# Attention units of 256 queries instead of 512, with the query and key projections in column groups, in one fused transformer layer

### What is the reference?

```python
h = _layernorm(x) * (1 + ca) + sa
q, k, v = h @ Wq, h @ Wk, h @ Wv            # 16, 4 and 4 heads of 16
q, k = _apply_rope(q), _apply_rope(k)
k, v = jnp.repeat(k, 4, axis=2), jnp.repeat(v, 4, axis=2)
attn = softmax(einsum('bshd,bthd->bhst', q, k) / 4)
x = x + ga * (einsum('bhst,bthd->bshd', attn, v).reshape(b, s, 256) @ Wo)
h = _layernorm(x) * (1 + cb) + sb
x = x + gb * (shared_expert(h) + sum_of_top4_of_60_experts(h))
```

### What does the change do?

A unit is now four heads by 256 queries: 16 units of 4 steps, and a step takes two key tiles, one for each exponential. `scores` writes 256 columns a matmul, eight a step. Key heads go from 3 down to 0. The maxima come in 128 slots of two, `LEAD` = 20 slots ahead of the steps, with one slot instead of two in the eight steps of `SHORT`. Within a step the first product with V (`output(n - 1, 0)`) stands in front of the second scores (`scores(n, 1)`) and waits for the first exponential alone.

The projections come in column groups: first the keys and query heads 12 to 15 of rows 0 to 511, then the other queries of those rows, then the keys of rows 512 to 1023; the rest and the values stand between the slots of the lead. VectorE turns and splits heads 12 to 15 and the keys of rows 0 to 511, GpSimd turns the others, ScalarE makes their high parts. The copies of the first half's transposed attention move from ScalarE to VectorE. Of the diff, the parts that order the work:

```diff
-    U = 2 * NG
-    LEAD = NT + 2
-    STEPS = U * NT
-    Q_FILL, O_FILL = [4 * NT + 5], []
-    fills = 4 * LEAD + 1
+    QW = 2 * P
+    U, UT = S // QW * NG, NT // 2
+    STEPS, SLOTS, LEAD = U * UT, 8 * U, 20
+    PAIRS = U // 2
+    SHORT = (5, 9, 17, 25, 33, 41, 49, 57)
+    SLOT_AT, issued = [], LEAD
     for n in range(STEPS):
-        fills += 4 * (n + LEAD < STEPS)
-        if n % NT == NT - 2 and n < STEPS - 2:
+        SLOT_AT.append(range(issued, min(issued + (1 if n in SHORT else 2), SLOTS)))
+        issued = SLOT_AT[-1].stop
...
+    FIRST_B, LAST_B = LEAD - 3, UT * (U - 2) + 2
...
+        def q_unit(u):
+            return NG - 1 - u % NG, u // NG
+        QK = [(0, "K", 3, 1), (0, "Q", 6, 1), (0, "Q", 7, 1), (1, "K", 3, 1), (0, "Q", 4, 2), (0, "K", 2, 1), (1, "K", 2, 1),
+              (0, "K", 0, 2), (0, "Q", 2, 2), (1, "K", 0, 2), (0, "Q", 0, 2), (1, "Q", 6, 2), (1, "Q", 4, 2), (1, "Q", 2, 2), (1, "Q", 0, 2)]
+        QK_BANK = (3, 0, 1, 3, 1, 3, 1, 3, 1, 0, 2, 3, 1, 0, 2)
+        QK_AT = (-1, -1, 0, 3, 5, 6, 8, 11, 12, 13, 14, 15, 16, 18, 19)
+        READY = {2: 2, 4: 3, 8: 5, 12: 6, 16: 8}
+        MOD_AT = (8, 11, 12, 13, 15, 16, 17, 18)
+        def max_part(m):
+            u, i = divmod(m, 8)
+            return u, i % 2, i // 2 % 2, i // 4
...
+            then(turn(1, NH, NH + NG, xhs[:, 1024:1280]))
...
+            turn(0, 8, 12, xhs[:, 1280:1536]).then_inc(s_ropes, 1)
+            turn(0, 0, 8, xhs[:, 1536:2048]).then_inc(s_ropes, 1)
+            low_part(0, 8, 12, 1)
+            low_part(0, 0, 8, 2)
+            pool.wait_ge(s_qkvev, 7)
+            turn(1, 0, NH, xhs[:, 0:1024]).then_inc(s_ropes, 1)
+            minus_max(0)
+            pool.wait_ge(s_split, 2)
+            pool.wait_ge(s_ql, 2)
             repeat_q(0)
-            pool.wait_ge(s_qs, 1)
-            pool.tensor_tensor(q_part(HALVES[1], 1), q1, q_part(HALVES[1], 0), ALU.subtract).then_inc(s_qs, 1)
+            low_part(1, 0, NH, 3)
             repeat_q(1)
...
+                if u >= 2 and u % 2 == 0:
+                    divide(u // 2 - 1)
...
+            def taken(bank, tiles, width, parts):
+                ahead[0] += 1
+                act.wait_ge(s_qkv, ahead[0])
+                src = BANK[bank][:, 0:len(tiles) * width].rearrange("p (t n) -> p t n", n=width)
+                for at, n, i, to in parts:
+                    ins = nc.scalar.activation(qkv[:, tiles[0]:tiles[-1] + 1, to:to + n], src[:, :, at:at + n], ACT.Copy, scale=powf[:, i:i + 1])
                 ins.then_inc(s_qkvev, 1)
...
+            ahead = [0]
+            rows_T1(0)
+            rows_T1(1)
+            act.wait_ge(s_scale, 1)
+            first_q = 12 * HD
+            taken(7, (0, 1), 8 * HD, ((0, 4 * HD, 0, first_q), (4 * HD, 4 * HD, 1, NH * HD)))
+            taken(0, (2, 3), 8 * HD, ((0, 4 * HD, 0, first_q), (4 * HD, 4 * HD, 1, NH * HD)))
+            taken(1, (0, 1), first_q, ((0, first_q, 0, 0),))
+            rows_T1(2)
+            rows_T1(3)
+            taken(2, (2, 3), first_q, ((0, first_q, 0, 0),))
+            qk(1)
+            taken(6, (4, 5, 6, 7), 4 * HD, ((0, 4 * HD, 1, NH * HD),))
+            qk(2)
+            taken(6, (4, 5), NH * HD, ((0, NH * HD, 0, 0),))
+            qk(3)
+            high_part(0, 8, 12, 1)
+            high_part(0, 0, 8, 2)
+            qk(4)
+            qk(5)
+            taken(0, (6, 7), NH * HD, ((0, NH * HD, 0, 0),))
+            qk(6)
+            act.wait_ge(s_qkv, 8)
+            act.wait_ge(s_va, 1)
+            nc.scalar.activation(VA[:, :, :, 0:HD], BANK[2].rearrange("p (t g d) -> p t g d", t=NT, g=NG), ACT.Copy,
+                                 scale=powf[:, 1:2]).then_inc(s_qkvev, 1)
+            qk(7)
+            high_part(1, 0, NH, 3)
+            qk(8)
+            qk(9)
+            later_mod(0)
+            qk(10)
+            qk(11)
+            qk(12)
...
+                half = slice(QW * (u % 2), QW * (u % 2) + QW)
+                act.wait_ge(pv_step, UT * (u + 1))
+                if u >= 2:
+                    act.wait_ge(s_div, u // 2)
+                nc.scalar.activation(OT[:, half], PV[:, half], ACT.Copy).then_inc(s_atev, 1)
...
-                if n in (STEPS - 10, STEPS - 9):
-                    attention_T(n - STEPS + 10)
...
+            tt, first = HALVES[0], slice(12, NH)
+            a, b, cs, R = rope_parts(tt, 12, NH + NG, QTf)
...
+            for m in range(SLOTS):
+                row_max(m)
...
+                    attention_T(0)
+                    attention_T(1)
...
+            def project_qkv(bank, first, tiles, lo, hi):
+                for i, t in enumerate(tiles):
+                    o = (first + i) * (hi - lo)
+                    for c in range(NC):
+                        ins = mm(BANK[bank][:, o:o + hi - lo], hT[:, c, t * P:(t + 1) * P], wqkv[:, c, lo:hi], start=c == 0, stop=c == NC - 1)
+                return ins
+            first_q, k_at, v_at = 12 * HD, NH * HD, (NH + NG) * HD
+            pe.wait_ge(s_trev, 1)
+            project_qkv(7, 0, (0, 1), first_q, v_at).then_inc(s_qkv, 1)
+            pe.wait_ge(s_trev, 2)
+            project_qkv(0, 0, (2, 3), first_q, v_at).then_inc(s_qkv, 1)
+            project_qkv(1, 0, (0, 1), 0, first_q).then_inc(s_qkv, 1)
+            pe.wait_ge(s_scale, 1)
+            rows_T1(2)
+            rows_T1(3)
+            project_qkv(2, 0, (2, 3), 0, first_q).then_inc(s_qkv, 1)
             pe.wait_ge(s_ident, 4)
             pe.wait_ge(s_pad, 3)
+            transpose_qk(0)
+            pe.wait_ge(s_qkvev, 2)
+            transpose_qk(1)
+            pe.wait_ge(s_trev, 4)
+            project_qkv(6, 0, (4, 5, 6, 7), k_at, v_at).then_inc(s_qkv, 1)
...
+            def projections_at(m):
+                if m == 1:
+                    pe.wait_ge(s_qkvev, 5)
+                if m in (1, 2):
+                    ins = project_qkv(6, m - 1, (3 + m,), 0, k_at)
+                    if m == 2:
+                        ins.then_inc(s_qkv, 1)
+                if m == 4:
+                    project_qkv(0, 0, (6,), 0, k_at)
+                if m == 7:
+                    project_qkv(0, 1, (7,), 0, k_at).then_inc(s_qkv, 1)
+                if m == 9:
+                    pe.wait_ge(s_qkvev, 4)
+                    project_qkv(2, 0, range(4), v_at, QKV)
+                if m == 10:
+                    project_qkv(2, 4, range(4, 8), v_at, QKV).then_inc(s_qkv, 1)
...
-            def scores_for_max(k, heads):
-                u, q, c = max_part(k)
+            def scores_for_max(m):
+                u, q, hp, c = max_part(m)
                 g, qh = q_unit(u)
-                q0 = (4 * qh + q) * P
-                for j in heads:
-                    rows = slice(AR * (j % 2), AR * (j % 2) + MR_ROWS)
-                    mm(fill(m_free), QT[rows, 2 * g + j // 2, q0:q0 + P], KT[rows, g, 512 * c:512 * c + 512], start=True, stop=True).then_inc(m_fill, 1)
+                q0 = (2 * qh + q) * P
+                for i in range(2):
+                    rows = slice(AR * i, AR * i + MR_ROWS)
+                    mm(fill(m_free), QT[rows, 2 * g + hp, q0:q0 + P], KT[rows, g, 512 * c:512 * c + 512], start=True, stop=True).then_inc(m_fill, 1)
...
             def scores(n, p):
-                u, tt = divmod(n, NT)
+                u, s = divmod(n, UT)
                 g, qh = q_unit(u)
                 if n:
                     pe.wait_ge(e_done, 2 * (n - 1) + p + 1)
-                keys = slice(tt * P, (tt + 1) * P)
-                for i in range(2):
-                    rows = slice(AR * i, AR * i + SR)
-                    ins = mm(EP[p][:, i, :], KT[rows, g, keys], QTB[rows, u % 2, p, :], start=True, stop=True)
+                keys = slice((2 * s + p) * P, (2 * s + p + 1) * P)
+                for j in range(2):
+                    for i in range(2):
+                        rows = slice(AR * i, AR * i + SR)
+                        ins = mm(EP[p][:, i, QW * j:QW * j + QW], KT[rows, g, keys], QTB[rows, u % 2, j, :], start=True, stop=True)
...
-            def output(n, half):
-                u, tt = divmod(n, NT)
+            def output(n, p):
+                u, s = divmod(n, UT)
                 g, qh = q_unit(u)
-                cols = slice(256 * half, 256 * half + 256)
-                if half == 0:
-                    pe.wait_ge(e_done, 2 * n + 2)
-                    if tt == 0 and u:
-                        pe.wait_ge(s_atev, u)
-                for j in range(4):
-                    ins = mm(PV[HP * j:HP * j + HP, cols], VA[:, tt, g, :], PT[n % 3][:, j, cols], start=tt == 0 and half == 0,
-                             stop=tt == NT - 1, skip_group_check=True)
-                if half == 1:
+                to = slice(QW * (u % 2), QW * (u % 2) + QW)
+                pe.wait_ge(e_done, 2 * n + p + 1)
+                if s == 0 and p == 0 and u:
+                    pe.wait_ge(s_atev, u)
+                for j in range(2):
+                    for i in range(2):
+                        h = 2 * j + i
```

(189 more changed lines are left out.)

289 lines of the change are left out of this document (102 added, 187 removed).

### Where does the old version spend its time?

How to read it: one execution, slowest core, us unless ns; L and a number is a source line. 1 busy time by engine, 2 the same in 40 slices (tenths; PEclk the granted TensorE clock), 3 DMA queues, 4 the chain that set the end, 5 groups by cost and what they waited for, 6 DMA issues and landing times.

```text
span 466.4 us, 9474 instructions
## 1 busy us (share of the span) xinstructions
PE 422.1 (90%) x3583; PEld 228.4 (49%) x3583; DVE 314.8 (67%) x741; ACT 257.4 (55%) x414; POOL 148.2 (32%) x180
## 2 busy tenths in 40 slices
PE   7999789999999999989999998977976996799995
PEld 4545423333323333334576776655653664466673
DVE  4967589999999999943476985463563244245457
ACT  2643478989999898988734244332332233133062
POOL 3141500303031230301210007665666455663400
PEclk9997589999999999999999999997999599889999
DMA  7500000000000000000110752597889688686192
GB/s 264 211 1 3 1 0 2 2 2 1 1 1 1 1 1 2 1 1 1 45 44 4 259 221 72 169 307 251 281 282 317 203 256 267 243 257 239 35 370 76
DMA packets 20537, 54.83 MB, mean 118 GB/s; under 512 B 4514, under 2 KB 8826, under 8 KB 20492
## 3 DMA queue, kind: packets, MB, share of 16 engines
q1 hardware_dynamic: 16075, 45.81, 28.8%
q0 software_dynamic: 4416, 8.41, 5.3%
HBM read 49.74 MB, written 8.13 MB: 124 GB/s over the span
## 4 chain that ended last, share of the span: by engine, by line
PE 48%; DVE 27%; issue 7%; another core or an unknown queue 6%; ACT 5%; DMA 4%; POOL 1%; SPq 0%; DVEq 0%; POOLq 0%; ACTq 0%
DVE mx L870 15%; PE EP L1653 9%; PE PM L1400 8%; PE EP L1388 4%; PE M L1354 3%; PE PM L1675 3%; PE EP L1506 3%; PE PM L1686 3%; PE EP L1306 2%; PE PM L1354 2%; ACT QS L680 1%; PE EP L1635 1%; DMA w<-ychoice 1%; DMA wide<-in_wmod 1%
## 5 line engine op out<-in xcount | busy, mean ns | idle before, releaser
L680 ACT ACTIVATE QS<-EP,exp_scale 128x1024 f32<-128x1024 f32 x128 | 135.1, 1114 | 11.0 <-PE EP L1388 9.9
L870 DVE TENSOR_REDUCE mx<-M 128x1 f32<-128x512 f32 x170 | 109.9, 682 | 12.8 <-PE PM L1354 6.4
L1400 PE MATMUL PM<-QS,VA 128*32 128x256 f32 x1024 | 80.6, 394 | 0.1
L1653 PE MATMUL EP<-w,QS 128*128 128x352 f32 (+1 forms) x244 | 70.9, 502 | 0.0
L733 ACT ACTIVATE OT<-EP 128x176 f32<-128x176 f32 x46 | 14.6, 318 | 92.5 <-PE EP L1653 74.5
L870 DVE TENSOR_REDUCE mx<-PM 128x1 f32<-128x512 f32 x86 | 58.6, 681 | 5.3 <-PE M L1354 4.6
L1354 PE MATMUL M<-KT,QT 48*128 48x512 f16 x170 | 54.2, 403 | 1.5 <-ACT QTB L634 0.8
L1388 PE MATMUL EP<-QTB,KT 50*128 50x512 f16 x256 | 52.5, 384 | 2.7 <-ACT QS L680 2.2
L527 POOL DMA_INDIRECT QS<-h2rows,tab x26 | 28.7, 1106 | 45.2 <-DVE tab L1089 37.6
L738 ACT ACTIVATE QS<-EP,modc 128x128 f32<-128x128 f32 x92 | 37.1, 458 | 10.3 <-remote 5.2
L1506 PE MATMUL EP<-segu,QR 128*128 128x352 f32 x128 | 41.0, 463 | 0.2
(11 more groups left out here) (289 smaller groups left out, 585.3 us busy)
## 6 DMA issues: line engine op xcount, KB each, us to landing
w<-in_w SPq DMA_DIRECT2D x61, 544.0 KB
w<-ychoice SPq DMA_DIRECT2D x8, 512.0 KB, 7.5
segu<-in_segu SPq DMA_DIRECT2D x1, 1408.0 KB, 10.3
x<-in_x SPq DMA_DIRECT2D x2, 512.0 KB, 5.3
wide<-in_wmod SPq DMA_DIRECT2D x1, 1024.0 KB, 7.6
h2rows<-qkv SPq DMA_DIRECT2D x2, 512.0 KB, 2.9
out<-x SPq DMA_DIRECT2D x8, 128.0 KB, 2.2
sedn<-in_sedn SPq DMA_DIRECT2D x1, 640.0 KB, 10.8
```

The lines of the kernel that those rows point to most:

```text
L680: nc.scalar.activation(PT[n % 3][:, 2 * p:2 * p + 2, :], EP[p][:, :, :], ACT.Exp, scale=exp_scale[:, 0:1]).then_inc(e_done, 1)
L870: nc.vector.tensor_reduce(out=mx[:, u % 2, q, j, c:c + 1], in_=src, axis=AX.X, op=ALU.max).then_inc(m_free, 1)
L1400: ins = mm(PV[HP * j:HP * j + HP, cols], VA[:, tt, g, :], PT[n % 3][:, j, cols], start=tt == 0 and half == 0, stop=tt == NT - 1, skip_grou ...
L1653: ins = mm(BANK[b][lo:lo + n, 0:I13], XGT[b][:, c * P + lo:c * P + lo + n], w[:, r, c * I13:(c + 1) * I13], start=c == 0, stop=c == NC - 1)
```

### How long did it take before?

| | before |
|---|---|
| three runs, us | 465.11, 465.71, 470.62 (median 465.71) |
| the profiled execution: own time, span, us | 468.55, 466.4 |
| busy over the span: TensorE, VectorE, ScalarE, GpSimd | 90%, 67%, 55%, 32% |
| chain that ended last: TensorE, VectorE, ScalarE | 48%, 27%, 5% |
| 35 to 45 us: granted TensorE clock; VectorE busy | 0.74; 7.74 of 10 us |
| 45 to 55 us: granted TensorE clock; VectorE busy | 0.50; 5.53 of 10 us |
| 65 to 75 us: granted TensorE clock; VectorE busy | 0.90; 9.14 of 10 us |
| 105 to 125 us: TensorE, VectorE, ScalarE busy of 20 us | 19.70, 18.88, 18.19 |
| 215 to 225 us: TensorE, VectorE, ScalarE busy of 10 us | 8.79, 5.46, 9.04 |

### What was predicted before the run?

VectorE's row maxima, with idle waiting on TensorE, were taken to bound 20 to 70 us, and ScalarE's exponentials and copies to fill the steps. Gains 9 + 2 - 1 = 10 us gave 455.5 us, range 447 to 463.

### Did it help?

Slower: a run takes 1.6% more time than it did.

| | before | after |
|---|---|---|
| median of ten runs, us | 467.59 (465.11 to 471.92) | 478.87 (472.75 to 483.78) |
| ratio after to before, 95% interval | | 1.0162, 1.0102 to 1.0221: slower |
| span of the profiled execution, us | 466.4 | 473.8 |
| first maximum starts at | 26.6 | 21.7 |
| first exponential starts at | 60.7 | 56.0 |

The kernel became 1.6% slower where 455.5 us and a gain of 10 us were forecast. The 7.4 us between the two spans come from three stretches: 4.7 us gained ahead of the first exponential, 8.1 us lost in the steps, 4.0 us lost behind them.

What follows compares the result with a forecast made beforehand.

Steps and rivals of the forecast that it cites:

- The steps: From first to last exponential: product with V ahead of second scores lets TensorE work during the second exponential; 2 us gained.
- The ways to the slower side that were named: TensorE paying for split score matmuls, then also stalls at unit starts: 469 us, then 475; chance of slower 0.06.
- The first priced the split of the score matmuls: In the 64 steps: 512 half-width score matmuls for 256, one more of 0.21 us each step; 13 us, giving 469 us.
- The second priced a stall of 0.4 us: At each of 16 unit starts, TensorE stalls 0.4 us, on top of the split's cost; takes 469 us to 475.
- The sum: Whole kernel: 9 us off the first exponential, 2 us from the steps, 1 us lost at the end; 10 us gained.
- Ahead of the first exponential: Before the steps: first maximum 3 us earlier, 6 of VectorE's 11.7 us idle gone; first exponential 9 us earlier.
- The end: First half's projection comes a step nearer the end, VectorE takes two copies of it after its last maximum; 1 us lost.

### Why was the prediction wrong?

The forecast was 455.5 us, 10 us faster (465.71 less 10 is 455.7); the kernel became slower by 1.6% (ratio 1.0162, 95% interval 1.0102 to 1.0221).

The main cause is what the change put in front of a step's second scores: the first product with V and, once in a unit, the transposes of the next queries. With the second scores put back in front of both and everything else of the change kept, the ratio to the kernel before is 0.9933 (0.9862 to 1.0003), and first to last exponential take 164.4 us, where the changed kernel has 173.0 and the kernel before 164.9. That run removes the loss; it does not bring the gain, since the terms of the lead and the end, below, fell short too.

- **The steps: 2 us gained were forecast, 8.1 us were lost. This is the step that failed.** It was argued that the product placed there lets TensorE work during the second exponential. The same text had said that nothing is slack in the steps, and TensorE works its list in order: what moves ahead of the second scores delays them. They now come 1.2 to 1.5 us behind the first instead of 0.45 to 0.6, so ScalarE no longer has two exponentials on hand, and its copy of the next queries falls where TensorE's next maxima wait for a bank of the ring. With the next queries' transposes put back behind the step's last maxima and the product left in front, the middle 32 of the 64 steps took 83.6 us, against 86.3 with the whole change and 82.2 with the second scores in front. So of 4.1 us lost in these steps 2.7 need the transposes there as well, and 1.4 stay with the product alone. With both put back they took 82.3, so the transposes' old place gains nothing where the second scores come first. The 1.4 us lie mostly in the step with the transposes of the sums (2.91 us, 2.65 with the second scores in front); which wait makes them was not separated by a run.
- **The ways to the slower side that were named.** The first priced the split of the score matmuls, one more of 0.21 us a step, 13 us. It was wrong: with full-width scores first to last exponential take 172.8 us, against 173.0. The second priced a stall of 0.4 us at each of 16 unit starts, 6.4 us, only on top of the first. It was near: the 2.7 us are 5.4 us over all steps, 0.34 us a unit. The sum had it at nothing. That its 475 us are near the measured 478.87 is luck all the same, since 13 us of them are the split, which cost nothing.
- **Ahead of the first exponential: 9 us were forecast, 4.7 us came in the profiled executions, in part by luck.** It was the sum of a first maximum 3 us earlier and 6 us less idle of VectorE. The first maximum came 4.9 us earlier (21.7 us, 26.6 before). The idle did not shrink: VectorE waits 10.3 us for the maxima's products between 18 us and the first exponential in both kernels. TensorE stood idle for 1.75 us from 28.4 us on, for GpSimd's low parts of the queries, its granted clock fell to half at 30.1 us, and its other work of the lead stood between the maxima. With eight unused matmuls in that gap the clock stayed at full and the first exponential came at 53.6 us, 7.1 us earlier than before; the 6.8 us at half clock therefore took 2.4 us. The kernel before had 17.1 us at half clock in its lead. In three variants that leave the lead as the change has it the clock stayed at half for 20.5 us, and the first exponential came at 62.5 to 63.3 us, later than the 60.7 us of the kernel before. So with about as long at half clock the new lead shows no gain.
- **The end: 1 us lost was forecast, 2.0 us came from the place, and 1.4 to 1.6 us more where the clock fell.** The place was right, the size too small. The first half's projection is later, its normalisation ends at 231.3 us, 1.2 us behind the end of the last exponential (229.0 and 1.1), and TensorE waits 2.39 us for it. Its next transposes start 2.5 us behind the start of the last exponential, 0.5 us in the kernel before, and 0.1 us with the maxima ended and that projection made four steps earlier; the steps stayed at 173.5 us there. The changed kernel's clock then fell to half for 3.4 us.

The Trainium skill, page "TensorE: Matmul & The Clock Gate", section "Part 1: The HAM clock gate", has an idle array run at 1.2 GHz. The traces agree: after TensorE was busy for 1.77 of the 4 us from 26 to 30 us the granted clock is 0.51 from 30 to 34 us, and 1.00 where the gap was filled (3.31 of 4 us busy).

### What carries over to other kernels?

Where an engine works its list in order and feeds two others, first give its next piece to the one whose wait lengthens the chain (here ScalarE), and put what nobody waits for yet behind; moving work "into a wait" is free only if nothing that ends a wait stands behind it. A wait of another engine that costs nothing in one order can enter the path in another, so judge a shared ring of buffers and the order together. When a gain in one stretch is read from one execution each, compare the clock of that stretch first. Filling a wait early in a kernel with unused matmuls can keep the clock for the work behind it; here that brought 2.4 us ahead of the first exponential.

### What did the runs show of the hardware?

Four normalising operations of VectorE on 128x256 took 4.50 us while GpSimd multiplied 128x1536 for 3.45 us, begun 0.06 us earlier: the first alone took 3.53 us, its like 0.40. Four of the same kind took 1.53 us later in the same trace. The kernel before has the same 4.50 us, hidden behind the last steps. The Trainium skill, page "SBUF — State Buffer", section "Who interferes with whom", says that a `tensor_scalar` of VectorE can enter a mode in which it shares ports with GpSimd, and that whoever issues first holds them for the whole instruction while the other waits. The order here agrees, the size roughly: the first ended 0.14 us behind GpSimd's, less than its own 0.40 us, and spans on GpSimd are rough. No run moved either of the two.

TensorE's clock, once at half in the lead, did not come back alike: it was full again at 37 to 38 us in the profiled execution of the change and in two variants of it (second scores in front; full-width scores), and at 52 to 54 us in three others (the next queries' transposes later; that and the second scores in front; maxima and projection earlier), though TensorE showed no idle from 34 us until then in those three. What decides between the two was not found.
